# Spline convolutions of a graph network: part of the source rows drawn by one-hot matmuls instead of gathered

## What was changed

Of the 202 groups, the edges of the first 64 are put by destination window (126 windows of 16 nodes) and by source section (7 sections of 7 blocks of 128 nodes) into dense tiles. `sort_blocks` ranks them by this key too; `one_hots` lets GpSimd scatter their records (now 22 numbers each) into a table; the new `dense_hots` makes and stores one-hots of the source for each window. In each convolution the rows of a window are drawn by 49 matmuls of these one-hots with x in three bf16 parts, and 126 of the 138 steps do one window and one gathered group; the last 12 do a gathered group alone. The destination windows of gathered tiles are 10 wide instead of 16 and stand in pairs of tiles with a base each, so there are four base loads and adds per group. In `one_hots` ScalarE makes the last 12 of 50 one-hots of a block. If a section overflows, the flag for the general path is set. The diff, cut to its core:

```diff
+DG = 64
+DW = 16
+DB = 7
+SECTIONS = -(-NB // DB)
+WINDOWS = 126
+UNROLL = 6
-W = 16
-OFF = (0, 0, 2, 6, 10, 14, 16, 22)
-SPAN = 32
-GW = SPAN + W
+W = 10
+OFF = (0, 2)
+SPAN = OFF[1] + W
+QUADS = J // 2
+GW = QUADS * SPAN
...
 def sort_blocks(nc, ctx, mem, q):
...
+                    count(0)
+                    v.tensor_tensor(q.rank[:, 0:half, 0:width], ranks[:, 0, :, :],
+                                    q.onehot[:, slot, 0:half, 0:width], ALU.mult)
+                    count(1)
+                    step(v.tensor_tensor(q.rank[:, half:, 0:width], ranks[:, 1, :, :],
+                                         q.onehot[:, slot, half:, 0:width], ALU.mult))
+                    count(2)
+                    if dense:
+                        step_d(v.tensor_reduce(q.rank_d, q.rank[:, :, KEYS:], AX.X, ALU.add))
+                    count(3)
+                    v.tensor_reduce(q.rank_f, q.rank[:, :, 0:KEYS], AX.X, ALU.add).then_inc(s["steps"], 1)
...
 def one_hots(nc, ctx, mem):
...
+            @block.gpsimd
+            def _(pool):
+                with pool.Fori(0, DG // 2) as i:
+                    for slot in range(2):
+                        g = 2 * i + slot
+                        pool.wait_ge(s[f"rows{slot}"], 16 * (i + 1))
...
+                        for j in range(J):
+                            nc.gpsimd.indirect_dma_start(
+                                mem.dense, bass.IndirectOffsetOnAxis(mem.index[:, slot, j:j + 1], 0),
+                                dense_row[:, slot, j * FIELDS:(j + 1) * FIELDS], None
+                            ).then_inc(s[f"scattered{slot}"], 16)
...
+                    for t in range(BY_DVE, TC):
+                        at = (t - BY_DVE) * P
+                        last = nc.scalar.activation(far[:, at:at + P], mem.iota_b[:, :], ACT.Abs,
+                                                    bias=lane[:, slot, t:t + 1], scale=-1.0)
...
+                    nc.scalar.activation(to_node[:, slot, BY_DVE * P:], far, ACT.Relu, bias=mem.ones[:, 0:1], saturate=False,
+                                         scale=-1.0).then_inc(s["made_last"], 1)
...
-                    v.tensor_tensor(to_node[:, slot, :].rearrange("p (t e) -> p t e", e=P),
-                                    mem.iota_b[:, :].unsqueeze(1).to_broadcast([P, TC, P]),
-                                    bcast(lane[:, slot, :], P), ALU.is_equal,
+                    v.tensor_tensor(to_node[:, slot, 0:BY_DVE * P].rearrange("p (t e) -> p t e", e=P),
+                                    mem.iota_b[:, :].unsqueeze(1).to_broadcast([P, BY_DVE, P]),
+                                    bcast(lane[:, slot, 0:BY_DVE], P), ALU.is_equal,
...
+def dense_hots(nc, mem):
...
+                def load(slot, u):
+                    sp.dma_start(lanes[:, slot].rearrange("p w n -> p (w n)"),
+                                 mem.dense_rows.rearrange("(u t) e -> u (t e)", t=2 * SECTIONS)[bass.ds(u, 1), :]
+                                 .to_broadcast([P, 2 * n])).then_inc(s[f"lanes{slot}"], 16)
+
+                def store(slot, u):
+                    sp.wait_ge(s["made"], u + 1)
+                    sp.wait_ge(s["made_last"], u + 1)
+                    sp.sem_inc(s["sp_passed"], 1)
+                    sp.dma_start(mem.dense_hots[bass.ds(2 * u, 2), :, :].rearrange("w p n -> p w n"),
+                                 hots[:, slot].rearrange("p w d n -> p w (d n)").bitcast(BF16)
+                                 ).then_inc(s[f"stored{slot}"], 16)
...
+                    for d in range(DB - 1):
+                        ins = v.tensor_scalar(hots[:, slot, :, d, :], lanes[:, slot], lane[:, d:d + 1], None,
+                                              ALU.is_equal, saturate=False)
...
 def conv_window(nc, mem, s, table, weights, root):
...
+    STEPS = GROUPS - DG
+    LOOPS = WINDOWS // UNROLL
+    TAIL = range(WINDOWS, STEPS)
...
+            def draw(slot, u, k):
+                pe.wait_ge(s[f"hots{slot}"], 16 * k + 16)
+                pe.wait_ge(s["values_ready"], u + 1)
+                pe.sem_inc(s["pe_passed"], 1)
+                for t in range(SECTIONS):
+                    for d in range(DB):
+                        b = t * DB + d
+                        last = nc.tensor.matmul(drawn_rows(t, t + 1), hots[:, slot, d, t, :], mem.parts[:, b, :],
+                                                start=(d == 0), stop=(d == DB - 1))
+                last.then_inc(s["drawn"], 1)
+
+            def sum_d(slot, u):
+                pe.wait_ge(s["used_d"], u + 3)
+                pe.wait_ge(s["kept_d"], u + 1)
+                for t in range(SECTIONS):
+                    last = nc.tensor.matmul(mem.ps[:, 2, 0:DW * KS * KS],
+                                            left_d[:, slot, t, :, :].rearrange("p k c -> p (k c)"),
+                                            right_d[:, slot, t, :, :].rearrange("p w k -> p (w k)"),
+                                            start=(t == 0), stop=(t == SECTIONS - 1))
+                last.then_inc(s["summed_d"], 1)
+
+            def sum_of_group(slot, u):
+                pe.wait_ge(s["used"], u + 3)
+                pe.wait_ge(s["kept"], u + 1)
+                for j in range(J):
+                    bank, col = j // 4, (j // 2 % 2 * SPAN + OFF[j % 2]) * KS * KS
+                    last = nc.tensor.matmul(mem.ps[:, bank, col:col + W * KS * KS],
+                                            left[:, slot, j, :, :].rearrange("p k c -> p (k c)"),
+                                            right[:, slot, j, :, :].rearrange("p w k -> p (w k)"),
+                                            start=(j % 4 == 0), stop=False, skip_group_check=True)
+                last.then_inc(s["summed"], 1)
...
+            def steps(i, first, last_loop):
+                for n in range(UNROLL):
+                    u, slot, pair = UNROLL * i + n, n % 2, UNROLL // 2 * i + n // 2
+                    if not (last_loop and n == UNROLL - 1):
+                        draw(1 - slot, u + 1, UNROLL // 2 * i + (n + 1) // 2)
+                    sum_d(slot, u)
+                    if n == 0 and not first:
+                        weigh_d(i - 1, pair - 1)
+                    if n % 2 == 0 and not (first and n == 0):
+                        weigh(pair - 1, i - 1 if n == 0 else i)
+                    sum_of_group(slot, u)
...
+            def add_parts(slot, u):
+                dve.wait_ge(s["drawn"], u + 3)
+                for first, end in ((0, 4), (4, SECTIONS)):
+                    added = v.tensor_reduce(values[:, slot, first:end, :].rearrange("p j c -> p (j c)"),
+                                            drawn_rows(first, end).rearrange("p (j t c) -> p j c t", t=3, c=C),
+                                            AX.X, ALU.add)
+                added.then_inc(s["values_ready"], 1)
...
+            def add(pair, sets):
+                dve.wait_ge(s["weighed"], pair + 2)
+                dve.sem_inc(s["dve_passed"], 1)
+                for n in range(2 * QUADS):
+                    base = dve.value_load(mem.base[0:1, bass.ds(QUADS * (2 * pair + DG) + n, 1)], min_val=0,
+                                          max_val=NPAD)
+                    dve.wait_ge(s["added"], 2 * QUADS * pair + sets + n + 1)
+                    dve.sem_inc(s["dve_passed"], 1)
+                    at = acc[:, bass.ds(base, SPAN)]
+                    v.tensor_tensor(at, at, mem.ps[0:C, 3, n * SPAN:(n + 1) * SPAN], ALU.add).then_inc(s["added"], 1)
...
+            def steps(i, first):
+                for n in range(UNROLL):
+                    u, slot, pair = UNROLL * i + n, n % 2, UNROLL // 2 * i + n // 2
+                    hot_and_right_d(slot, u)
+                    add_parts(slot, u)
+                    make_left_d(slot, u)
+                    hot_and_right(slot, u)
+                    make_left(slot, u, pair)
+                    if n % 2 and not (first and n == 1):
+                        add(pair - 1, i - 1 if n == 1 else i)
...
         one_hots(nc, ctx, mem)
+        dense_hots(nc, mem)
```

More of the change, by code:

```diff
@@ L225, in windows_on_vector @@
     dve.wait_ge(s["base_all"], 1)
[L226 to L231, removed]
+    rel3 = rel[:, :].rearrange("p (g j) -> p g j", j=2)
+    half = PAIR_BASES // 2
+    v.tensor_tensor(rel3[:, 0:half], rel3[:, 0:half], bcast(mem.ps[:, 0, 0:half], 2), ALU.subtract)
+    step(v.tensor_tensor(rel3[:, half:], rel3[:, half:], bcast(mem.ps[:, 2, 0:half], 2), ALU.subtract))
+    step(v.tensor_scalar(rel3[:, :, 1], rel3[:, :, 1], float(-OFF[1]), None, ALU.add))
     step(v.tensor_reduce(mem.small[:, 0:1], rel[:, :], AX.X, ALU.max))
@@ L376, in __init__ @@
         self.place_on_axis = room(3 * CT).rearrange("p (d t) -> p d t", d=3)
+        dense = mem.parts[:, :, :].rearrange("p b f -> p (b f)").bitcast(F32)
+        self.dense_tile, self.dense_key, self.dense_limit, self.dense_aside = (
+            dense[:, n * DT:(n + 1) * DT] for n in range(4))
```

(111 more changed lines are left out.)

576 lines of the change are left out of this document (414 added, 162 removed).

## What the kernel has to compute

```python
def _sconv(x, src, dst, basis, wi, W, R, b):
    n = x.shape[0]
    z = jnp.einsum('nc,kco->nko', x, W)
    msg = jnp.zeros((src.shape[0], W.shape[2]), x.dtype)
    for s in range(basis.shape[1]):
        msg = msg + basis[:, s, None] * z[src, wi[:, s]]
    agg = jax.ops.segment_sum(msg, dst, num_segments=n)
    ...
    return agg + x @ R + b
...
X = segment_sum(w * X[col], row)            # first layer, three times
x = _bn(_leaky(_sconv(...)) + x, g, be)     # second layer, three times
laplacian = segment_sum(w * (u[col] - u[row]), row)   # third layer
out = segment_sum(x[col], row)              # fourth layer
```

## The kernel as it stood

| what | before |
|---|---|
| device time, median of 3 | 11157.05 us (11154.34 to 11159.97) |
| profiled execution, own time / span | 11168.32 us / 11166.5 us |
| TensorE matmul busy | 6493.5 us (58%) |
| TensorE weight load busy | 5291.2 us (47%) |
| VectorE busy | 5509.9 us (49%) |
| ScalarE busy | 2441.2 us (22%) |
| GpSimd busy | 7064.5 us (63%) |
| granted TensorE clock, mean | 0.781 |
| HBM read / written | 628.95 MB / 114.66 MB |

### Its profile

The page is one execution under the profiler, slowest core; times in us unless marked ns, Lnnn a source line. Parts: engine busy times, 40 slices in busy tenths (PEclk is TensorE's granted clock), DMA queues, the critical chain, the costliest instruction groups (busy, mean ns, idle before and its releaser), DMA issues. The chain is left out here.

```text
span 11166.5 us, 222476 instructions
## 1 busy us (share of the span) xinstructions
PE 6493.5 (58%) x78380; PEld 5291.2 (47%) x78380; DVE 5509.9 (49%) x9822; ACT 2441.2 (22%) x5238; POOL 7064.5 (63%) x7464
## 2 busy tenths in 40 slices
PE   3444444311888866666665666666666666666677
PEld 1222222211788755545455554554555544455677
DVE  5444444489666634444443444444434444443766
ACT  1111111100555511111111111111111111111444
POOL 5777777700455567777774777777747777776444
PEclk7566666555999878888886888888868888888888
DMA  1000000078666511111110111111101111111565
GB/s 45 9 10 9 9 9 9 9 272 305 239 233 233 204 19 21 21 21 21 21 21 16 21 21 21 21 21 21 21 16 21 21 21 21 21 21 18 189 212 201
DMA packets 476234, 745.37 MB, mean 67 GB/s; under 512 B 217956, under 2 KB 392341, under 8 KB 468758
## 3 DMA queue, kind: packets, MB, share of 16 engines
q1 hardware_dynamic: 269290, 660.96, 17.9%
q0 software_dynamic: 206848, 83.15, 5.2%
HBM read 628.95 MB, written 114.66 MB: 67 GB/s over the span
## 5 line engine op out<-in xcount | busy, mean ns | idle before, releaser
L1409 POOL DMA_INDIRECT arena<-node_table,index_slots x4848 | 4581.2, 945 | 1867.7 <-issue 1444.5
L1463 PE MATMUL ps<-arena 128*128 128x256 f32 x9696 | 2933.2, 469 | 1843.5 <-DVE arena L1543 1839.6
L1463 PEld LDWEIGHTS ps<-arena 128*128 128x128 f32 x9696 | 2276.5, 241 | 2431.2 <-issue 1990.8
L534 POOL DMA_INDIRECT records_by_block<-arena x1616 | 1549.5, 959 | 661.2 <-issue 591.8
L920 POOL TENSOR_TENSOR arena<-arena 128x416 f32<-128x416 f32 x980 | 928.0, 947 | 1486.4 <-ACT arena L1016 1485.9
L1531 DVE TENSOR_TENSOR arena<-dst_in_window,ps 128x128 f32<-128x128 f32 x606 | 173.9, 287 | 2586.0 <-PE ps L1463 2586.0
L1536 DVE TENSOR_TENSOR arena<-arena,ps 128x2048 f32<-128x2048 f32 x606 | 1386.4, 2288 | 76.9 <-DVE arena L1531 20.9
L1486 ACT ACTIVATE arena<-ps 128x512 f32<-128x512 f32 x606 | 627.2, 1035 | 2874.5 <-PE ps L1463 2874.5
L979 PE MATMUL ps<-x_parts,arena 128*128 128x32 bf16 x36015 | 1051.5, 176 | 205.9 <-DVE x_parts L1066 179.2
L1470 PE MATMUL ps<-arena 128*32 128x96 f32 x9696 | 855.3, 247 | 496.3 <-ACT arena L1488 496.3
L979 PEld LDWEIGHTS ps<-x_parts,arena 128*128 128x128 fp8e4 x36015 | 987.9, 96 | 230.3 <-issue 227.7
(11 more groups left out here) (215 smaller groups left out, 5259.2 us busy)
## 6 DMA issues: line engine op xcount, KB each, us to landing
arena<-onehot_of_dst SPq DMA_DIRECT2D x245, 800.0 KB, 6.3
arena<-onehot_of_src SPq DMA_DIRECT2D x245, 800.0 KB, 4.4
arena<-dst_lane_rows SPq DMA_DIRECT2D x49, 1600.0 KB, 8.8
arena<-node_table,index_slots POOLq DMA_INDIRECT x4848, 2.4
arena<-basis_factors SPq DMA_DIRECT2D x606, 80.0 KB, 1.9
onehot_of_dst<-arena SPq DMA_DIRECT2D x49, 800.0 KB
onehot_of_src<-arena SPq DMA_DIRECT2D x49, 800.0 KB
records_by_block<-arena POOLq DMA_INDIRECT x1616, 2.1
```

The costliest lines, as they stand in the source:

```text
L534: nc.gpsimd.indirect_dma_start(mem.records, bass.IndirectOffsetOnAxis(q.place[:, slot, j:j + 1], 0), q.slot[:, slot, j, :], None).then_inc ...
L1409: nc.gpsimd.indirect_dma_start(stage[:, slot, j, :], None, table, bass.IndirectOffsetOnAxis(mem.index[:, slot, j:j + 1], 0)).then_inc(s[f" ...
L1463: last = nc.tensor.matmul(out, left[:, slot, j, :, :].rearrange("p k c -> p (k c)"), right[:, slot, j, :, :].rearrange("p w k -> p (w k)") ...
```

## Measured

New time over old: 0.9951, so close to no change.

The changed kernel takes 11,102.69 us (median of 5, 11,097.37 to 11,109.57) against 11,157.05 us (also median of 5): ratio 0.9951, 95% interval 0.9937 to 0.9964. It is faster by 0.5%, where 5.7% had been forecast, and the time lies outside the stated range. The profiled executions have spans of 11,101.0 and 11,166.5 us, 65.5 us apart.

| stretch | before, us | after, us | difference |
|---|---|---|---|
| start to first record scatter | 85.0 | 130.9 | +45.9 |
| record scatters of the sort | 2,151.0 | 2,457.0 | +306.0 |
| one-hot stage (after: with the dense scatters) | 594.0 | 1,095.2 | +501.2 |
| dense one-hots | none | 501.2 | +501.2 |
| first propagations | 1,062.5 | 1,072.4 | +9.9 |

The account below looks back on a forecast made before the run. GpSimd's row gathers were taken to pace the convolutions before, three overlapping engines near 10 us after. Convolutions saving about 1,420 us against 790 us more preparation gave net -630: 10,525 us, range 10,200 to 10,850.

Parts of the forecast that it names:

- A convolution step takes 11.2 us; all three save about 1,420 us: Convolutions: 126 steps of 11.2 us and 12 of 10 make 1,546 us each instead of 2,020; three save about 1,420.
- three engines near 10 us that overlap badly: Convolution step: GpSimd, VectorE and TensorE each near 10 us, chained through the drawn rows, won't overlap fully, hence 11.2 us.
- The guess that TensorE's clock would rise: Convolutions: TensorE needs 9.5 to 11 us a step, its clock probably higher than before because it idles less.
- Four dependent adds of 0.4 to 0.5 us each: Convolution step on VectorE: four dependent adds at 0.4 to 0.5 us, beside 7.6 us of products and sums, some 10 together.
- Sorting gets 190 us longer: Sort: close to GpSimd's rate, with place in the loop; extra steps and base loads add some 190 us.
- The one-hot stage gets 130 us longer: One-hot stage: 512 scatters at 1.26 us take 645 us on GpSimd, where the stage took about 540; plus 130.
- The dense one-hots take 470 us: New dense one-hots: moving 63 x 2.07 MB at 306 GB/s takes 430 us, and reading the records 40.
- The strongest way that I named for a slower kernel: Convolutions: draw, reduction, left side and matmul in series, 13.5 us a step, saving only 510; kernel 11,440 us; slower: chance 0.06.
- Preparation was priced at 790 us: Before the convolutions: sorting, one-hot stage and dense one-hots together cost 790 us more.

## Afterwards

### Why the prediction was wrong

The forecast was 10,525 us, a gain of 630; the kernel gained 54. The main cause: the 512 new scatters of dense records run while VectorE builds the one-hots, and GpSimd's indirect DMA stands still during those VectorE instructions (the one in its fast form, 3.55 us, and the one with two inputs in SBUF, 5.22 us). A scatter takes 1.6 us on average instead of 0.96, up to 5.9, and since ScalarE loads the next rows only behind the scatters, the whole one-hot loop slows with them: that stage takes 1,095 us, where it took 594. With the scatters left out the stage took 530 us and the kernel 10,534.9 us. With the same scatters but the second input of both VectorE instructions in PSUM every scatter took 0.96 us, the stage 837 us and the kernel 10,851.4 us. So the standstill is worth at least 258 of the 501 us. Of the 243 that are left, most is a second cause: the rows are loaded one group of eight scatters to a block, 49 blocks for 64 groups, and the scatters left over behind the last block (142 in the changed kernel, 124 in that run) leave VectorE idle for 174 to 194 us. Loading them faster while nothing holds the scatters up was not tried.

Point by point:

- **A convolution step takes 11.2 us; all three save about 1,420 us.** It is 11.1 us in the second and third convolution and 11.8 in the first, and they save 1,437. The size was right and the reason was not. The saving is in part luck too: a convolution took 2,072 us before where I had 2,020, and 1,589 on average after where I had 1,546, and the two errors nearly cancel. I had three engines near 10 us that overlap badly. In fact VectorE alone is full, at 11.0 us a step: 7.07 us a step back to back and 7.8 us a pair of steps for eight adds. When seven of eight base loads were left out, the step went to 10.2 us, close to GpSimd's pace of 10.0, and the convolutions lost another 461 us. The guess that TensorE's clock would rise was right: 0.91 over the convolutions, against 0.82.
- **Four dependent adds of 0.4 to 0.5 us each.** They took 0.98 us (7.8 / 8). The kernel before loaded its two bases ahead of four adds, and I priced the adds by the distance between two that had no load in it. A load costs 0.62 us in a row and 0.76 us between adds.
- **Sorting gets 190 us longer.** Its scatters take 306 us longer and start 46 us later. Three of the four base loads in every group are 212 us of it (one load per group: 2,245 us instead of 2,457); the other 94 us of the 306 were not tried. Of the 46 us at the start, 29 are a wait for the DMA that clears the table of dense records, 9.7 MB, a term that the sum did not have.
- **The one-hot stage gets 130 us longer.** This is the step that failed: +501 us. I took the longer of two engines, 645 us for GpSimd beside VectorE, as if they ran side by side. (645 less the 540 that I took for the old stage is 105, not 130, and the old stage measured 594; that is small beside the error.) In the run where VectorE makes all one-hots and waits for nothing of GpSimd, VectorE kept its 10.8 us a block, GpSimd got 1.8 scatters into each, and the stage took 1,159 us: close to the sum of the two loops, some 530 us for VectorE (49 blocks) and 645 for GpSimd.
- **The dense one-hots take 470 us.** 501 us, at 291 to 293 GB/s where I took 306.
- The strongest way that I named for a slower kernel, a step of 13.5 us by work in series, did not come (by my own formula it would have saved some 550 us, not 510). The time was lost in a stage to which I gave one term of 130 us and no rival.

Preparation was priced at 790 us and cost 1,354. Of the 564 us too little, 371 are the one-hot stage, 162 the sort and its start, 31 the dense one-hots.

The Trainium skill, page "SBUF — State Buffer", section "Who interferes with whom", describes a port pair that VectorE and GpSimd share, and says that a VectorE instruction with at most one SBUF input, outside its two-port modes, does not contend for it. The traces agree: under such instructions of 6.8 us each scatter took 0.96 us. The same section tells that a `tensor_tensor` with two SBUF inputs contends only with GpSimd instructions that read SBUF, and was not seen to stall a DMA; here it did stall the indirect DMA, in each of the 48 scatters that met it alone (4.8 us or more, until 0.83 us after its end), so the measurement decides for this case.

ScalarE's twelve one-hots are worth about 60 us with the scatters in place: without that part the kernel took 11,181.2 us and was as fast as before (ratio 1.0006).

### What to carry to other kernels

Work put on GpSimd as indirect DMAs is free only beside VectorE instructions that leave it alone: read in the trace what VectorE runs in that very stretch, and add the two durations where VectorE's instruction has two SBUF inputs or is a `tensor_scalar` in its fast form (3.55 us for 6,400 elements here, its scalar in SBUF too). Moving one operand to PSUM can make a stage shorter even where it makes the VectorE instruction longer. Give such DMAs a pace of their own, too: rows that are loaded one group to a block leave the surplus groups to the end (here 124 to 142 scatters; a faster pace without the standstill was not tried). And count register loads as work of 0.6 to 0.8 us each when an address comes from a table: with a base for each pair of tiles the product of the right side fell from 2.29 to 1.49 us a step, but the loads that one run left out had cost 2.7 us a step (half of 7.8 - 2.5, the time of eight adds with eight loads and with one).

### What was unexpected of the hardware

That GpSimd is held by VectorE instructions with two inputs in SBUF, and not by a cast of the same length with one, shows also at the start of a convolution in the changed kernel (start us, duration us, engine, operation [idle before]):

```profile
7012.56 1.79 DVE L2046 CAST x_parts<-arena 128x1568 bf16<-128x1568 f32 x1 [5.20 <-DMA arena<-node_table]
...
7013.11 0.94 POOL L1743 DMA_INDIRECT arena<-node_table,index_slots  x1 [0.30 <-issue]
...
7014.38 1.80 DVE L2047 TENSOR_TENSOR arena<-arena,x_parts 128x1568 f32<-128x1568 f32 x1
...
7015.60 1.39 POOL L1743 DMA_INDIRECT arena<-node_table,index_slots  x1 [0.30 <-issue]
...
7018.03 1.79 DVE L2049 TENSOR_TENSOR x_parts<-arena,x_parts 128x1568 bf16<-128x1568 f32 x1
7018.54 2.10 POOL L1743 DMA_INDIRECT arena<-node_table,index_slots  x1 [0.30 <-issue]
```

Under the cast, with one input, a gather takes 0.94 us. Under either subtraction, with two inputs in SBUF, it ends 0.8 us after VectorE does (16.99 after 16.18, 20.64 after 19.82). VectorE is never the one held up in these rows: its instructions have their usual length, and GpSimd alone pays.
